# Relation rows made block by block inside the edge loop of a four-layer graph network

### What does this kernel compute?

```python
# layer 2: a gated edge convolution, then residual and norm
e = jnp.concatenate((x[src], x[dst] - x[src]), axis=1)
h = jnp.einsum('ec,oc->eo', e, W) * inv + (bn_beta - bn_mean * inv)
h = h * jax.nn.sigmoid(h)
x = _layernorm(x + jax.ops.segment_sum(h, src, num_segments=N), axis=-1)
# layer 3: 32 relations, attention over the edges
h_proj = jnp.einsum('nd,rde->rne', x, relation_weight)   # 32 rows for each node
t_r, h_r = h_proj[etype, src], h_proj[etype, dst]
att = jnp.sum(t_r * jnp.tanh(h_r + efeat), axis=-1)
# softmax of att over the edges of each dst, sum of x[src] * a, two 64 x 64 products, residual, norm
```

### What does the change do?

The relation stage is gone as a stage. After a block's sum is taken, VectorE computes its mean and variance (bn_stats) and a first guess of the inverse root by an integer trick; GpSimd refines it by three Newton rounds, normalises the block and splits it into bf16 planes; TensorE turns them and makes one quarter of a block's products in each step; ScalarE copies each quarter from PSUM and issues the stores in halves of a block (1 MB). VectorE writes the 32 copies of each node's own row in two operations for each block, where it wrote them in one operation for 128 nodes before. The weights' planes are made in the stage ahead of the loop; EdgeRest runs ahead of the loop; the clearing of two arrays moves from GpSimd in the relation stage to VectorE in the stage after it; the reload of the nodes moves into the attention stage. After the loop, eleven more slots empty the pipeline.

```diff
+                    if g == len(parts) // 3:
+                        dve.wait_ge(w_first, 1)
+                        v.tensor_tensor(w_left[:, :], w_raw[:, :], first_w, ALU.subtract)
+                        dve.drain().then_inc(w_left_ready, 1)
+                    if g == 3 * len(parts) // 4:
+                        dve.wait_ge(w_second, 1)
+                        v.tensor_tensor(third_w, w_left[:, :], second_w, ALU.subtract)
...
+                    if g == len(parts) // 6:
+                        act.wait_ge(w_loaded, 32)
+                        nc.scalar.copy(first_w, w_raw[:, :])
+                        act.drain().then_inc(w_first, 1)
+                        nc.scalar.copy(mixed_w[0:D, :], first_w[0:D, :])
+                    if g == len(parts) // 2:
+                        act.wait_ge(w_left_ready, 1)
+                        nc.scalar.copy(second_w, w_left[:, :])
+                        act.drain().then_inc(w_second, 1)
...
+        self.y = sb("y", [BLK, 2, 2, 2, D], bf16)
+        self.x_t, self.ident16 = sb("x_t", [P, 2, 2, P], bf16), sb("ident16", [P, P], bf16)
+        self.out = sb("out", [BLK, 2, plan.rel // 2, 2 * D])
...
+        self.back_ps = [chip.psum[:, (4 + s) * CHUNK + CHUNK // 2:(4 + s) * CHUNK + CHUNK // 2 + P].bitcast(bf16)
+                        .rearrange("p (k c) -> p k c", k=2) for s in range(2)]
+        self.product_ps = [chip.psum[0:BLK, (6 + t) * CHUNK:(7 + t) * CHUNK] for t in range(2)]
...
+    def tail(self, relate):
+
+        steps = 2 * self.GROUPS
+        loops = self.plan.nb // 2
+        for n in range(steps + 3):
+            relate(loops + n // steps, n % steps)
+
+    def there(self, b):
+
+        return not isinstance(b, int) or 0 <= b < self.plan.nb
+
+    def quarter(self, h, k, late):
+
+        at = k - late
+        if at >= 4:
+            return 2 * (h - 1) + 1, at - 4
+        return (2 * (h - 1), at) if at >= 0 else (2 * (h - 2) + 1, at + 4)
...
+    def gpsimd(self, pool):
+        nc, plan = self.nc, self.plan
+        g = nc.gpsimd
+
+        def node(h, s):
+            b = 2 * h + s
+            row = self.x[:, bass.ds(b, 1), :].rearrange("p o d -> p (o d)")
+            mean, var, root = self.mean_var[:, s, 0:1], self.var[:, s, :], self.scale[:, s, :]
+            pool.wait_ge(self.stats_ready, b + 1)
+            pool.nop(nofuse=True)
+            for _newton in range(3):
+                g.tensor_tensor(self.step1[:, :], root, root, ALU.mult)
+                pool.drain()
+                g.tensor_tensor(self.step1[:, :], self.step1[:, :], var, ALU.mult)
+                pool.drain()
+                g.tensor_scalar(self.step1[:, :], self.step1[:, :], -0.5, 1.5, ALU.mult, ALU.add)
+                pool.drain()
+                g.tensor_tensor(root, root, self.step1[:, :], ALU.mult)
+                pool.drain()
+            node = self.node[:, s, :]
+            g.tensor_scalar(node, self.whole[:, s, :], mean, root, ALU.subtract, ALU.mult)
+            pool.wait_ge(self.back, b + 1)
+            pool.nop(nofuse=True)
+            pool.drain()
+            y = self.y[:, s, :, :, :]
+            g.tensor_copy(y[:, 0, 0, :], node)
+            g.tensor_copy(row, node)
+            pool.drain()
+            g.tensor_tensor(self.left[:, :], node, y[:, 0, 0, :], ALU.subtract)
+            pool.drain()
+            g.tensor_copy(y[:, 0, 1, :], self.left[:, :])
+            pool.drain()
+            g.tensor_tensor(y[:, 1, :, :], broadcast(self.left[:, :], 1, 2), broadcast(y[:, 0, 1, :], 1, 2), ALU.subtract)
+            pool.drain().then_inc(self.y_ready, 1)
+
+        with pool.Fori(0, plan.nb // 2) as h:
+            for s in range(2):
+                node(h, s)
...
         def take(h, s):
+            b = 2 * h + s
+            if not self.there(b):
+                return
             dve.wait_ge(self.scattered, steps * h + (G * s + 2 * G))
...
+            row = self.x[:, bass.ds(b, 1), :].rearrange("p o d -> p (o d)")
+            v.tensor_reduce(self.block[:, :], self.sum_ps[s][0:BLK, :].rearrange("p (k d) -> p d k", d=D), AX.X, ALU.add)
+            dve.drain().then_inc(self.added, 1)
+            v.scalar_tensor_tensor(out=self.whole[:, s, :], in0=self.block[:, :], scalar=self.cells.verdict[0:BLK, 0:1], in1=row,
+                                   op0=ALU.mult, op1=ALU.add)
+            dve.drain()
+            v.bn_stats(self.stats[:, :], self.whole[:, s, :])
+            dve.drain()
+            v.bn_aggr(self.mean_var[:, s, :], self.stats[:, :])
+            dve.drain()
+            v.tensor_scalar(self.var[:, s, :], self.mean_var[:, s, 1:2], LN_EPS, None, ALU.add)
+            dve.drain()
+            v.tensor_single_scalar(self.halved[:, :], self.var[:, s, :].bitcast(I32), 1, op=ALU.arith_shift_right)
+            dve.drain()
+            v.tensor_scalar(self.scale[:, s, :].bitcast(I32), self.halved[:, :], -1.0, ROOT_GUESS, ALU.mult, ALU.add)
+            dve.drain().then_inc(self.stats_ready, 1)
+
+        def turned(h, s):
             b = 2 * h + s
-            v.tensor_reduce(self.block[:, :], self.sum_ps[s][0:BLK, :].rearrange("p (k d) -> p d k", d=D), AX.X, ALU.add)
-            dve.drain()
-            v.scalar_tensor_tensor(out=self.sums[:, bass.ds(b, 1), :].rearrange("p o d -> p (o d)"), in0=self.block[:, :],
-                                   scalar=self.cells.verdict[0:BLK, 0:1],
-                                   in1=self.x[:, bass.ds(b, 1), :].rearrange("p o d -> p (o d)"), op0=ALU.mult, op1=ALU.add)\
-                .then_inc(self.added, 1)
+            if not self.there(b):
+                return
+            dve.wait_ge(self.back, b + 3)
+            dve.nop(nofuse=True)
+            if not isinstance(b, int) or b >= 2:
+                dve.wait_ge(self.product, self.quarters * (b - 1))
+                dve.nop(nofuse=True)
+            v.tensor_copy(self.x_t[:, s, :, 0:BLK], self.back_ps[s][:, :, 0:BLK]).then_inc(self.xt_ready, 1)
+
+        def own_rows(h, k):
+            b, q = self.quarter(h, k, 3)
+            if q % 2 or not self.there(b):
+                return
+            half = q // 2
+            if isinstance(b, int) and b == 0:
+                dve.wait_ge(self.pad_stored, 32)
+            else:
+                dve.wait_ge(self.out_stored[half], 32 * b)
+                dve.nop(nofuse=True)
+            own = self.x[:, bass.ds(b, 1), :].rearrange("p o d -> p (o d)")
+            v.tensor_scalar(self.out[:, half, :, D:2 * D], broadcast(own, 1, plan.rel // 2), 1.0, None, ALU.mult)\
+                .then_inc(self.own_ready, 1)
+
+        def relate(h, k):
+            if k in (1, 5):
+                turned(h - 1, k // 4)
+            own_rows(h, k)
+            if k == 2:
+                take(h - 1, 1)
...
+        v.tensor_copy(self.ident16[:, :], self.chip.ident[:, :])
+        dve.drain()
+        rest.vector(dve)
         lines(0, 0)
         lines(0, 1)
         dve.sem_inc(self.third_ready, G)
+        dve.sem_inc(self.xt_ready, 2)
         self.stretch(dve, body)
-        h = plan.nb // 2 - 1
-        third_part(h, steps - 1)
-        take(h, 1)
-
-    def scalar(self, act):
+        third_part(plan.nb // 2 - 1, steps - 1)
+        self.tail(relate)
...
+        def relate(h, k):
+            b, q = self.quarter(h, k, 3)
+            if not self.there(b):
+                return
+            half, part = divmod(q, 2)
+            act.wait_ge(self.product, self.quarters * b + q + 1)
+            act.nop(nofuse=True)
+            if part == 0:
+                if isinstance(b, int) and b == 0:
+                    act.wait_ge(self.pad_stored, 32)
+                else:
+                    act.wait_ge(self.out_stored[half], 32 * b)
+                    act.nop(nofuse=True)
+            into = self.out[:, half, part * self.per:(part + 1) * self.per, :]
+            nc.scalar.copy(into[:, :, 0:D], self.product_ps[part].rearrange("p (r d) -> p r d", d=D)).then_inc(self.taken, 1)
+            if part == 1:
+                act.drain()
+                act.wait_ge(self.own_ready, 2 * b + half + 1)
+                act.nop(nofuse=True)
+                rows = self.out_rows[b][half]
+                for at, to in pieces(BLK):
+                    act.dma_start(rows[at:to], self.out[at:to, half, :, :]).then_inc(self.out_stored[half], 16)
...
             if g == 0:
                 pe.wait_ge(self.added, 2 * h + s + 1)
+                pe.nop(nofuse=True)
+                pe.wait_ge(self.xt_ready, 2 * h + s + 1)
...
+        def turn(h, s):
+            b = 2 * h + s
+            if not self.there(b):
+                return
+            pe.wait_ge(self.y_ready, b + 1)
+            pe.nop(nofuse=True)
+            for k in range(2):
+                last = nc.tensor.transpose(self.back_ps[s][:, k, 0:BLK], self.y[:, s, k, :, :].rearrange("p k d -> p (k d)"),
+                                           self.ident16[0:BLK, 0:BLK])
+            last.then_inc(self.back, 1)
+
+        def products(b, q, s):
```

(146 more changed lines are left out.)

176 lines of the change are left out of this document (17 added, 159 removed).

### What does the profiler show before the change?

The page is one execution under the profiler, slowest core; times in us unless marked ns, Lnnn a source line. Parts: engine busy times, 40 slices in busy tenths (PEclk is TensorE's granted clock), DMA queues, the critical chain, the costliest instruction groups (busy, mean ns, idle before and its releaser), DMA issues. The chain is left out here.

```text
span 5408.4 us, 151735 instructions
## 1 busy us (share of the span) xinstructions
PE 3848.2 (71%) x53685; PEld 3301.3 (61%) x53685; DVE 4189.4 (77%) x6976; ACT 2044.7 (38%) x3339; POOL 1608.2 (30%) x1667
## 2 busy tenths in 40 slices
PE   4728888789938867888884985666666666666664
PEld 4627777568837756888882325555555555555554
DVE  7779999556688878999996337777777777777775
ACT  0016666422210014666662433333333333333331
POOL 0020000000000000000001007777777777777770
PEclk9999999789969988999996995555555555555556
DMA  1013323235616636777773986555555555555551
GB/s 34 0 46 133 129 126 133 98 133 219 226 64 221 222 115 183 214 214 213 214 213 93 397 341 149 143 144 141 144 142 142 143 141 143 143 141 145 143 141 18
DMA packets 740003, 830.96 MB, mean 154 GB/s; under 512 B 602168, under 2 KB 610085, under 8 KB 714354
## 3 DMA queue, kind: packets, MB, share of 16 engines
q1 hardware_dynamic: 685942, 719.39, 42.7%
q0 software_dynamic: 53984, 110.54, 8.2%
HBM read 636.82 MB, written 192.88 MB: 153 GB/s over the span
## 5 line engine op out<-in xcount | busy, mean ns | idle before, releaser
L2610 POOL DMA_INDIRECT a_srow<-relations,a_idx x1616 | 1550.7, 960 | 493.9 <-issue 492.7
L2755 PE MATMUL psum<-a_planes,a_hot 128*128 128x64 bf16 x12120 | 755.4, 241 | 57.6 <-DVEq L2636 53.2
L2755 PEld LDWEIGHTS psum<-a_planes,a_hot 128*128 128x128 bf16 x12120 | 685.6, 129 | 109.0 <-issue 81.1
L911 PE MATMUL psum<-lin_planes,lin_counts 125*128 125x192 bf16 x7650 | 670.4, 248 | 11.1 <-ACT lin_counts L848 5.6
L911 PEld LDWEIGHTS psum<-lin_planes,lin_counts 125*128 125x128 bf16 x7650 | 640.2, 99 | 23.8 <-issue 13.9
L2787 PE MATMUL psum<-a_weight,a_srow 128*65 128x40 f32 x3232 | 394.0, 309 | 298.9 <-ACT a_weight L2731 298.9
L749 DVE TENSOR_TENSOR lin_room<-lin_hot_iota,lin_cur 125x1024 bf16<-125x1024 bf16 (+1 forms) x742 | 581.8, 855 | 22.7 <-issue 16.2
L2787 PEld LDWEIGHTS psum<-a_weight,a_srow 128*65 128x65 f32 x3232 | 370.6, 229 | 325.2 <-issue 325.2
L2722 ACT CAST a_planes<-psum 128x768 bf16<-128x768 f32 x202 | 161.4, 799 | 1017.2 <-DVEq L2631 1007.3
L848 ACT CAST lin_counts<-psum 128x500 bf16<-128x500 f32 (+1 forms) x689 | 410.3, 710 | 285.4 <-PE psum L893 281.3
L1987 PE MATMUL psum<-e_now,e_lines 125*128 125x64 bf16 x8100 | 476.4, 193 | 42.9 <-DVE e_lines L1869 40.9
(11 more groups left out here) (418 smaller groups left out, 7034.0 us busy)
## 6 DMA issues: line engine op xcount, KB each, us to landing
e_lines<-edge_keys SPq DMA_DIRECT2D x200, 832.0 KB, 5.1
lin_counts<-count_store SPq DMA_DIRECT2D x100, 1600.0 KB, 6.2
relations<-r_rows SPq DMA_DIRECT2D x49, 2048.0 KB, 6.3
count_store<-lin_counts SPq DMA_DIRECT2D x50, 1600.0 KB, 5.2
a_win<-relations SPq DMA_DIRECT2D x808, 96.0 KB
a_keys<-pair_keys SPq DMA_DIRECT2D x202, 256.0 KB, 4.1
a_ef<-in_edge_attr_dram SPq DMA_DIRECT2D x201, 256.0 KB
a_srow<-relations,a_idx POOLq DMA_INDIRECT x1616
```

Source lines behind the costliest of these rows:

```text
L911: last = self.nc.tensor.matmul(lin.sum_ps[s], lin.counts[0:BLK, s, h, :], lin.planes[0:BLK, h, :], start=(h == 0), stop=(h == plan.nb - 1))
L2610: pool.indirect_dma_start(out=srow[:, b, j, 0:2 * D], out_offset=None, in_=table, in_offset=bass.IndirectOffsetOnAxis(ap=idx[:, b, j:j + 1 ...
L2755: last = nc.tensor.matmul(head_ps[b][:, j * D:(j + 1) * D], hot[:, b, c, j * P:(j + 1) * P], planes[:, b, k, q, c, :], start=(c == 0 and k ...
```

### What were the times without the change?

| what | value |
|---|---|
| median of three runs | 5404.73 us |
| the profiled execution | 5410.17 us |
| its span | 5408.4 us |
| TensorE busy over the span | 3848.2 us (71%) |
| VectorE busy | 4189.4 us (77%) |
| ScalarE busy | 2044.7 us (38%) |
| GpSimd busy | 1608.2 us (30%) |
| first and last tile compare of the edge loop start at | 2077.1 and 2867.8 us |

### What was expected?

Before the change VectorE was taken to bound the edge loop, TensorE close behind, and stores the relation stage; after it, both engines level at about 19 us a block. 5405 - 275 + 210 = 5340 us, range 5255 to 5445.

### What happened to the run time?

Change in run time: +5.3%.

The kernel with the change takes 5685.5 us (median of 4 runs, 5679.64 to 5717.56) against 5406.23 us for the one before: 1.053 times the time, interval 1.049 to 1.057. It is slower by 279 us, where 65 us less were forecast.

A forecast was written before the change was run, and what follows sets the result against it.

The forecast's parts named there:

- The way to slower: Edge loop: GpSimd's 18 dependent operations, queueing behind VectorE, keep TensorE standing at the turn; 23 us a block, 5475 us; slower 0.19.
- The gains behind the loop: Relation stage after the edge loop: some 343 us go, less the moved rest part and small charges; gain near 275 us.
- The added work: Edge loop, each block: VectorE gets 2.8 us more, TensorE 4.4 to 5 us for 20 matmuls; both then need about 19 us.
- The step that failed: Edge loop: engines wait for each other at times and GpSimd holds VectorE up; 20.3 us a block, loop grows about 210 us.
- a 5.4 us cast: Sign from the trace before: a VectorE cast beside GpSimd's memsets, taken to show that GpSimd holds VectorE up now and then.

### Why was the prediction wrong?

It was wrong in direction: a gain of 65 us was forecast with a chance of 0.77, and the kernel became 279 us slower. The way to slower that it named, TensorE standing until GpSimd's chain is done, with a chance for slower of 0.19 and a time of 5475 us, is what happened, and stronger than it was priced: 27.3 us for a block in place of 23.

**The main cause.** TensorE stands 5.8 us in each of the 50 blocks (81.4 us in 14 waits) until GpSimd has finished a chain of 18 small operations, one after the other, and then runs at a granted clock of 0.50 for some 5 us, which costs about another 2.2 us. A block takes 27.3 us in place of the 20.3 forecast. With TensorE turning the planes of the block before, all other work unchanged but the table's rows in the wrong block, a block took 19.1 us and the kernel 5280.4 us, 405 us less than with the change and 2.3% below the kernel before it.

**The gains behind the loop: right within 3%.** 275 us net were forecast for taking the relation stage off the path. The traces give 299.7 us behind the loop, less 22.6 us ahead of it and 8.9 us in the later stages: 268 us.

**The added work: right in sum.** The sum said that VectorE and TensorE would both need about 19 us for a block, from 2.8 us more on VectorE and 4.4 to 5 us more on TensorE. Without the wait the block took 19.1 us with TensorE 99.4% busy. TensorE's 20 products measured 5.3 us, a little over the 4.4 to 5 forecast. VectorE's two copies of the own row were put at 1.3 us together (two halves of the 1.226 us that they were taken from make 1.2) and measured 0.69 us each. With one copy in place of 16 in each half, blocks still came every 27.3 us. The DMA engines were not the limit either: busy 0.91 in the kernel with 19.1 us blocks, 0.69 in the one with 27.3.

**The step that failed: the latency of GpSimd's chain.** The forecast put 1.3 us in a block (20.3 against 19) for the mutual waits of TensorE and VectorE and for GpSimd's hold on VectorE, and nothing for TensorE's wait for the chain. It never summed the chain, not even for its way to slower, where it named the queueing behind VectorE and took 23 us for a block without a working. There it also had TensorE at the turn (the transposition of the block's planes) some 5 us after the statistics; it was 8.8 us, and 14.4 - 8.8 = 5.6 us is the wait. In its sum the effect stood in one direction only: a 5.4 us cast in the trace before was VectorE kept back by GpSimd's memsets, and here it is GpSimd that is kept back by a busy VectorE. An operation on one number in a partition, 0.19 us alone, took some 0.8 us because it ended with the VectorE operation under way; the chain took 14.4 us, against 6.9 us for the last block, where VectorE was idle. This held also beside VectorE's float32 subtractions of two tiles in SBUF, not only beside its bf16 compares. The Trainium skill, page "SBUF — State Buffer", section "🔬 SBUF: two separate sides", says that GpSimd shares a pair of ports with VectorE operations in a two-port mode or with two SBUF inputs (the latter only against a GpSimd operation that reads SBUF), and that whoever starts first holds the pair for the whole instruction. The trace agrees: four operations of the chain in a row ended within 0.06 us of the VectorE operation beside them, two of which read two tiles in SBUF as float32.

**A second miss of the same step: the clock.** The forecast put nothing for TensorE's clock, which was 1.00 in the loop before. A wait of 5.8 us was followed by some 5 us at 0.50. When the wait was filled with 88 matmuls whose results nothing reads, in an inner loop, the block fell from 27.3 to 25.1 us and the kernel to 5599.8 us, though the same chain still had to end first. The granted clock read 0.95 all through that loop, which stays unexplained, so the 2.2 us are the size of this term and not its exact value.

**How far cutting the chain goes.** With one Newton round in place of three, eight operations fewer, the chain was 3.6 us shorter and not 8 x 0.93 = 7.4, a wait of 2.1 us stayed, the clock still fell to 0.50 for 3.4 us in every second block, and the kernel took 5438.6 us. As TensorE waits less, VectorE is fuller, and the rest of the chain gets slower. Turning the planes one block later removed the wait outright; a version that does this and keeps the rows in their own block was not tried.

### What carries over to other kernels?

Before small dependent work is put on GpSimd beside a busy VectorE, count its operations and charge each with one whole operation of VectorE (0.93 us here), not with its own time (0.19 us): 18 of them make 16.7 us, and 14.4 to 17.6 us were measured. Then compare the sum with the time until the first engine needs the result, here 8.8 us. If it does not fit, look first whether the consumer can stand a stage later in the program: the same work took 405 us more with the wait than without it. A wait of TensorE can cost more than its length: the 5.8 us here cost about 8, since the clock was low when it went on.

### What did the runs show of the hardware that was not expected?

- Beside the busy VectorE of this loop GpSimd advanced by about one operation for each VectorE operation, even with operations of 125 x 1 numbers: 0.8 us in place of 0.19. VectorE hardly paid in the kernel with the change: its 128x3328 compare took 1.079 us on average before and 1.083 after.
- TensorE, at a granted clock of 0.99 to 1.00 until then, was granted 0.50 for its first 5 us of work after a wait of 5.8 us. With one Newton round and waits of 2.1 us the clock still fell to 0.50 for 3.4 us in every second block, and the mean of the loop was 0.96.
- The same result stage at the end of the kernel took some 30 us more in two of the eight profiled executions: 159.4 and 159.5 us behind the last gather of the attention stage, where the granted clock was 0.50 from some 40 us on, against 124 to 131 us in the others. No run shows what decides between the two.
- An unrolled loop of TensorE that had run with 54 instruction packets in the whole kernel did not any more once it was lengthened by 180 matmuls, or by 44 float32 ones: there were 269 and 245 packets, and TensorE stood up to 3.7 and 4.7 us in every second block. Written as an inner loop a fill of 88 matmuls brought 54 packets again. The Trainium skill, page "Runtime: NRT & Kernel Launch", section "🔬 Instruction fetch mechanics", says that a taken branch to a place that is not held on the engine forces a fetch by DMA before the engine goes on. The 269 and 245 packets and the stops agree with that; by the same rule the body was held before it was lengthened, as the loop then branched back without them.
